# First-layer biases of the experts folded into the weights, with new places for a transpose, a load and a ranking step

## The edit

The first layer's bias is put into the weights. Since the features of a row sum to zero, the weight row of feature 0 is subtracted from every row of the first weights and of the gate's weights; feature 0 of the data is then replaced by 1, and weight row 0 by the bias. The bias matmul of `up` goes away, and the bias rows that an expert stage loads hold only the second layer's. To do this, the first weights' preparation loads a broadcast row beside each expert's weights, and subtracts it. Besides, `flip_a` of the next tile comes ahead of `down`, the high weights of the second expert stage are loaded in two parts ahead of the end of attention B and one behind it, the residual rows of the last stage are loaded one by one, and one ranking step of the last sequence stands some matmuls later.

```diff
@@ VectorE, attention A
-    tensor_scalar(hh[:, t], X[:, bt % 3, t], mvs[:, 1, t, 0:1], r2[:, t:t + 1], ALU.subtract, ALU.mult)
+    tensor_scalar(hh[:, t, 1:D], X[:, bt % 3, t, 1:D], mvs[:, 1, t, 0:1], r2[:, t:t + 1], ALU.subtract, ALU.mult)
...
-                    def norm_w1(i):
-                        e.wait_ge(d_w1s, 16 * i + 16)
-                        for kc in range(2):
-                            e.tensor_scalar(stage[:, kc], stage[:, kc], nw[:, kc:kc + 1], None, ALU.mult).then_inc(v_w1, 1)
+                    def norm_w1(i, kc):
+                        e.wait_ge(d_w1s, 32 * i + 32)
+                        e.scalar_tensor_tensor(stage[:, kc], stage[:, kc], nw[:, kc:kc + 1], share[:, 0:512], ALU.mult,
+                                               ALU.subtract).then_inc(v_w1, 1)
...
+                            if bt == 0 and hl:
+                                norm_w1(p, 0)
+                                norm_w1(p, 1)
...
-                        if bt == 0:
-                            norm_w1(p)
@@ DMA queue, attention A, first sequence
+                                e.dma_start(share[:, 0:512], w0D[k].partition_broadcast(128)).then_inc(d_w1s, 16)
+                                if i:
+                                    e.wait_ge(p_w1, 2 * i - 1)
+                                    e.dma_start(w1hD[:, j], W1h[:, j % W1_STAY].bitcast(F32)).then_inc(d_w1o, 16)
+                                    e.wait_ge(p_w1, 2 * i)
+                                    e.dma_start(w1lD[:, j], stage[:].rearrange("p a b -> p (a b)")).then_inc(d_w1o, 16)
                                     e.wait_ge(d_w1o, 32 * i)
                                 e.dma_start(stage[:].rearrange("p a b -> p (a b)"), T["w1"][:, k]).then_inc(d_w1s, 16)
...
+                            e.dma_start(W1A[0:1, 0:W1_STAY, 0].bitcast(F32), first[0][:, 0:W1_STAY]).then_inc(d_w1o, 16)
+                            e.dma_start(w1hD[0:1, :, 0:512], first[0]).then_inc(d_w1o, 16)
+                            e.dma_start(w1lD[0:1, :, 0:512], first[1]).then_inc(d_w1o, 16)
@@ TensorE, attention B, last units
-                            if p == 6 and bt:
+                            if p == 6 and bt and nx:
...
                             turn_p(u, 2)
+                            if p == 6 and bt == NB - 1:
+                                e.wait_ge(q.v_lg, bt)
+                                e.wait_ge(r_st, 9)
+                                rank(e, 1, bt - 1)
@@ TensorE, experts
-                        e.matmul(o[:], on[:, a:a + 1].broadcast_to([128, 128]), BR[:, 0:512], start=True, stop=False)
                         for kc in range(2):
...
-                            e.matmul(o[:], XTh[:, k, kc], wh, start=False, stop=False)
+                            e.matmul(o[:], XTh[:, k, kc], wh, start=kc == 0, stop=False)
                             e.matmul(o[:], XTh[:, k, kc], wl, start=False, stop=False)
                             i = e.matmul(o[:], XTl[:, k, kc], wh, start=False, stop=kc == 1)
...
+                    flip_a(0)
                     for a in range(NS):
-                        flip_a(a)
                         if a + 3 < NS:
                             flip_x(a + 3)
                         if a + 2 < NS:
                             up(a + 2)
+                        if a + 1 < NS:
+                            flip_a(a + 1)
                         down(a)
@@ GpSimd, experts
+                    for n in range(4, 8):
+                        put_ids(e, ph, BL - 1, n)
                     for a in range(NS):
                         if a + 6 < NS:
                             gather(e, ph, q, a + 6)
-                        if a < 4:
-                            put_ids(e, ph, BL - 1, a + 4)
@@ DMA queue, second expert stage
+                        for x in ((0, 2), (5, 8)):
+                            x = slice(*x)
+                            e.dma_start(flat(W1h[:, x]), w1hD[:, x]).then_inc(d_w, 16)
                         e.wait_ge(q.a_q, 2 * NU)
                         e.wait_ge(q.p_lo, 2 * NU)
-                        e.dma_start(flat(W1h[:]), w1hD).then_inc(d_w, 16)
+                        e.dma_start(flat(W1h[:, 2:5]), w1hD[:, 2:5]).then_inc(d_w, 16)
...
+                        for bt in range(NB):
+                            if bt == NB // 2:
+                                fetch_ids(e, ph, 1)
+                            e.wait_ge(f_up, T0 + (14 + 3 * bt if bt < NB // 2 else 32 + 4 * bt))
+                            e.dma_start(xr[:, bt], rDv[1][bt]).then_inc(d_xr, 16)
```

More of the change, by code:

```diff
@@ L70, in program @@
         bD = dram("bD", [2, E * 768])
+        w0D = dram("w0D", [E, 512])
         w1hD, w1lD = dram("w1hD", [128, E, 1024]), dram("w1lD", [128, E, 1024])
@@ L88, in program @@
         gb = sb("gb", [128, E])
+        nw0, gw0 = sb("nw0", [128, 1]), sb("gw0", [128, E])
         mhalf = sb("mhalf", [128, TT])
@@ L471, in attention_a @@
                 share = hh[:].rearrange("p t d -> p (t d)")
+                first_rows = share[0:E, 512:1024]
                 def turned(bt, kc):
@@ L659, in gate_logits @@
                         if bt == 0:
-                            e.wait_ge(v_gw, 1)
+                            e.wait_ge(v_gw, 4)
                         for t in range(TT):
@@ L810, in scalar @@
                     exps(1)
-                    e.wait_ge(d_b0, 16)
+                    e.wait_ge(d_b0, 32)
                     e.copy(bh[:], stage[:, 0, 0:48]).then_inc(a_bh, 1)
@@ L878, in gate_in @@
                                 e.wait_ge(q.m_h, 2 * bt)
+                            else:
+                                e.memset(hh[:, :, 0:1], 1.0)
                         for t in (2 * half, 2 * half + 1):
-                            i = e.tensor_scalar(hh[:, t], X[:, bt % 3, t], mvs[:, 1, t, 0:1], r2[:, t:t + 1], ALU.subtract,
-                                                ALU.mult)
+                            i = e.tensor_scalar(hh[:, t, 1:D], X[:, bt % 3, t, 1:D], mvs[:, 1, t, 0:1], r2[:, t:t + 1],
+                                                ALU.subtract, ALU.mult)
                         if half:
@@ L943, in gate_norm @@
                     def gate_norm():
-                        e.wait_ge(d_gw, 48)
+                        e.wait_ge(d_gw, 80)
                         e.tensor_tensor(gw[:], gw[:], nw[:].rearrange("p (k a) -> p k a", a=1).broadcast_to([128, 2, E]),
                                         ALU.mult).then_inc(v_gw, 1)
-                    def norm_w1(i):
-                        e.wait_ge(d_w1s, 16 * i + 16)
-                        for kc in range(2):
-                            e.tensor_scalar(stage[:, kc], stage[:, kc], nw[:, kc:kc + 1], None, ALU.mult).then_inc(v_w1, 1)
+                        e.tensor_scalar(gw0[:], gw0[:], nw0[:, 0:1], None, ALU.mult).then_inc(v_gw, 1)
+                        e.wait_ge(d_b0, 32)
+                        e.tensor_scalar(first_rows, first_rows, nw0[0:E, 0:1], None, ALU.mult).then_inc(v_gw, 1)
+                        e.wait_ge(v_gw, 2)
+                        e.tensor_tensor(gw[:], gw[:], gw0[:].rearrange("p (a k) -> p a k", a=1).broadcast_to([128, 2, E]),
+                                        ALU.subtract).then_inc(v_gw, 1)
+                    def norm_w1(i, kc):
+                        e.wait_ge(d_w1s, 32 * i + 32)
+                        e.scalar_tensor_tensor(stage[:, kc], stage[:, kc], nw[:, kc:kc + 1], share[:, 0:512], ALU.mult,
+                                               ALU.subtract).then_inc(v_w1, 1)
                     def between(u, s):
@@ L970, in between @@
                                 top_two(e, q, at - 48, bt - 1, lg, v8, i8, if8, dv)
-                            elif at == 55:
+                            elif at == 53:
                                 top_two(e, q, 3, bt - 1, lg, v8, i8, if8, dv)
-                            elif at == 57:
+                            elif at == 54:
                                 route(e, q, 0, bt - 1, 0)
@@ L1196, in sync @@
                             e.dma_start(gb[:], T["gate_b"].partition_broadcast(128)).then_inc(d_gw, 16)
+                            e.dma_start(nw0[:], T["norm_w"][0, 0:1].partition_broadcast(128)).then_inc(d_gw, 16)
+                            e.dma_start(gw0[:], T["gate_wT"][0, 0].partition_broadcast(128)).then_inc(d_gw, 16)
                             e.dma_start(WO[:], T["wo"][0]).then_inc(d_wo, 16)
@@ L1203, in sync @@
                     e.dma_start(stage[:, 0, 0:48], T["mlp_b"]).then_inc(d_b0, 16)
+                    e.wait_ge(p_qs, 4)
+                    e.dma_start(first_rows, T["w1"][0, :, 0:512]).then_inc(d_b0, 16)
                     e.wait_ge(a_bh, 1)
                     e.dma_start(bD[0].rearrange("(p n) -> p n", p=128), bh[:].bitcast(F32)).then_inc(d_b1, 16)
+                    e.wait_ge(v_gw, 4)
+                    e.dma_start(w0D, first_rows).then_inc(d_b1, 16)
                     e.wait_ge(v_bl, 1)
@@ L1220, in sync @@
```

(54 more changed lines are left out.)

## The program it belongs to

```python
x = x + attn_a(layernorm(x))        # 16 heads of 64, alibi, causal; x is (8, 512, 256)
x = x + ffn(layernorm(x))           # 8 experts, top 2
x = x + attn_b(layernorm(x))        # 8 heads of 128, rope, causal
x = x + ffn(layernorm(x))           # the same weights again

def ffn(x):
    h = x * rsqrt(mean(x * x) + eps) * norm_w
    logits = h @ gate_w.T + gate_b
    vals, idx = top_k(logits, 2)
    wts = softmax(vals)
    t1 = einsum('td,efd->tef', h, mlp1_w) + mlp1_b
    act = swiglu(t1)                # clipped at 7, alpha 1.702
    y = einsum('tei,edi->ted', act, mlp2_w) + mlp2_b
    return sum(take(y, idx) * wts)
```

## Where the time went without the edit

| what | value |
|---|---|
| time, median of 3 executions | 2244.84 us (2243.43 to 2253.97) |
| the profiled execution's own time, and its span | 2254.18 us, 2252.4 us |
| TensorE matmul busy | 2119.0 us, 94% |
| VectorE busy | 1530.0 us, 68% |
| ScalarE busy | 1442.0 us, 64% |
| GpSimd busy | 1293.2 us, 57% |
| chain that ended last, TensorE's share | 76% |
| granted TensorE clock, mean | 0.978 |

### Profiler output for the unedited kernel

One profiled execution on the slowest core, in us unless ns is written; L12 is line 12 of the kernel. 1 busy time (PEld: TensorE's weight loads), 2 busy tenths in 40 slices (PEclk: granted clock), 3 DMA queues, 4 the chain that ended last, 5 costly groups with the idle time before them and its releaser, 6 DMA issues.

```text
span 2252.4 us, 38399 instructions
## 1 busy us (share of the span) xinstructions
PE 2119.0 (94%) x11652; PEld 1713.2 (76%) x11652; DVE 1530.0 (68%) x4349; ACT 1442.0 (64%) x3737; POOL 1293.2 (57%) x1458
## 2 busy tenths in 40 slices
PE   7999999999999999899988999999999999799992
PEld 6677777777777777677876788788888888587882
DVE  7768686868686858367756767567676676456665
ACT  5868686868686867344444777667777676534443
POOL 4756565656555545467654646566676655456661
PEclk9999999999999999999999999999999999899996
DMA  3320000000000001434332001001010000522426
GB/s 130 132 85 29 1 29 1 29 1 29 1 29 1 20 3 48 147 97 109 108 126 67 20 10 38 29 20 48 10 38 29 1 20 13 211 71 74 166 88 243
DMA packets 55141, 132.34 MB, mean 59 GB/s; under 512 B 12257, under 2 KB 30209, under 8 KB 53921
## 3 DMA queue, kind: packets, MB, share of 16 engines
q1 hardware_dynamic: 37216, 92.58, 11.3%
q0 software_dynamic: 17728, 37.32, 6.1%
HBM read 81.51 MB, written 48.35 MB: 58 GB/s over the span
## 4 chain that ended last, share of the span: by engine, by line
PE 76%; DVE 7%; ACT 6%; issue 4%; POOL 3%; DMA 3%; another core or an unknown queue 0%; SPq 0%; DVEq 0%; ACTq 0%; POOLq 0%
PE bank L621 6%; PE bank L1431 5%; PE bank L1451 5%; PE bank L643 5%; PE bank L2141 5%; PE bank L603 4%; PE bank L1416 3%; PE bank L588 3%; PE bank L2116 3%; PE bank L2115 3%; PE bank L1331 3%; PE bank L2117 3%; PE bank L589 2%; PE bank L1333 2%; PE bank L1332 2%
## 5 line engine op out<-in xcount | busy, mean ns | idle before, releaser
L1111 POOL TENSOR_TENSOR P<-P,rc 128x128 f32<-128x128 f32 (+3 forms) x512 | 354.9, 726 | 357.6 <-DVE rc L929 357.3
L921 DVE CUSTOM_DVE_ANT_0 P<-bank,tab 128x512 f32<-128x512 f32 (+3 forms) x512 | 240.3, 485 | 117.0 <-PE bank L589 114.6
L765 ACT ACTIVATE P<-P,mn 128x128 f32<-128x128 f32 (+3 forms) x512 | 281.6, 552 | 38.5 <-DVE mn L921 34.1
L776 ACT COPY PT<-bank 128x512 f32<-128x512 f32 (+1 forms) x384 | 194.4, 516 | 98.0 <-PE bank L603 90.8
L1930 POOL TENSOR_TENSOR q<-rf,q 128x512 fp32r<-128x512 f32 x128 | 163.2, 1298 | 136.5 <-ACT q L1553 136.4
L1923 POOL TENSOR_TENSOR rf<-rp 128x512 f32<-128x512 f32 x128 | 163.8, 1280 | 134.5 <-DVE rp L1750 133.1
L603 PE MATMUL bank<-cst,P 128*128 128x128 f32 x1280 | 207.4, 277 | 14.7 <-POOL P L1111 7.5
L2191 ACT ACTIVATE sgf<-glf 128x256 f32<-128x256 f32 x142 | 59.3, 418 | 239.3 <-DVE glf L2262 239.2
L2348 POOL DMA_INDIRECT yD<-Yf,place x142 | 139.1, 980 | 125.8 <-ACT Yf L2205 110.7
L588 PE MATMUL bank<-q 128*128 128x512 f32 (+3 forms) x512 | 185.1, 372 | 9.4 <-DVE mn L921 5.1
L603 PEld LDWEIGHTS bank<-cst,P 128*128 128x128 f32 x1280 | 153.5, 141 | 42.6 <-ACT PT L776 11.4
(11 more groups left out here) (237 smaller groups left out, 5989.6 us busy)
## 6 DMA issues: line engine op xcount, KB each, us to landing
hD<-hh SPq DMA_DIRECT2D x16, 512.0 KB, 2.6
W1lf<-w1lD SPq DMA_DIRECT2D x2, 4096.0 KB, 13.2
yg<-yD SPq DMA_DIRECT2D x14, 512.0 KB, 4.6
X<-in_x SPq DMA_DIRECT2D x8, 512.0 KB, 4.6
stage<-in_w SPq DMA_DIRECT2D x8, 512.0 KB, 3.6
w1hD<-W1A SPq DMA_DIRECT2D x8, 512.0 KB, 2.6
w1lD<-stage SPq DMA_DIRECT2D x8, 512.0 KB, 3.6
rD<-xn SPq DMA_DIRECT2D x8, 512.0 KB, 2.9
```

What stands on the lines that cost most here:

```text
L765: i = e.activation(ps, ps, ACT.Exp, bias=mn[:, pb, t:t + 1], scale=-1.0, accum_out=rs[:, pb, t:t + 1])
L776: e.copy(PT[:, h % 2, PTO[cs[0]]:PTO[cs[0]] + w], bank[4 + n % 2][:, 0:w]).then_inc(q.a_pt, 1)
L921: e.tensor_tensor_reduce(out=P[:, pb, OFF[t]:OFF[t] + w], in0=score(h, t), in1=tab[:, 512 - w:512], scale=-SLOPES[h % 16], scalar=3e38, op ...
L1111: i = e.tensor_tensor(ps, ps, rc[:, h % 3, t:t + 1].broadcast_to([128, w]), ALU.mult)
```

## A guess before measuring

TensorE was taken to set the pace in the two expert layers. Gains of 31 (tiles), 10 (second expert layer's start) and 5 (activations), less 3 (first attention block), made 43 us: 2202 us, range 2182 to 2226.

## Measured

New time over old: 1.0067, so slower.

| what | before | after |
|---|---|---|
| median of 10 executions each, us | 2246.39 (2242.47 to 2253.97) | 2262.13 (2255.82 to 2270.71) |
| ratio to before, 95% interval | | 1.0067 (1.0049 to 1.0085) |
| span of the profiled execution, us | 2252.4 | 2263.5 |
| TensorE matmul busy, us | 2119.0 | 2100.6 |
| VectorE busy, us | 1530.0 | 1560.6 |

The change made the kernel slower by 0.67%, some 16 us. TensorE has less to do than before and VectorE has 30.6 us more.

A forecast was written before the change was run, and what follows sets the result against it.

The forecast's parts named there:

- the gain of the tiles: Expert layers' up projection: removed bias matmul saves 142 x 0.27 = 38 us, less 7 for GpSimd-paced tiles, leaving 31.
- the start of the second expert stage: TensorE's 8.2 us wait for bias rows there: about 7 us back, plus 3 from matmuls at the lower clock.
- The cost of the first sequence: First attention block: the extra broadcast row in the subtraction, and eight experts through one buffer, cost 3 us.
- The strongest way to slower: First attention block: in-order VectorE stands at dependent loads of eight experts, 86 us lost, about 2288 us; chance of slower 0.05.
- The 5 us for the turn of the activations: Expert layers: turning the activations earlier removes most of TensorE's 7.3 us of waits for them, say 5 us.

## Afterwards

### Why the prediction was wrong

I forecast 43 us less and the kernel took 16 us more. The main cause is a change of order on VectorE that the forecast did not price: in attention A's first sequence the weight preparation was moved ahead of the copy of the next keys, which TensorE waits for. With the preparation alone put back behind that copy, and all else as changed, the kernel took 2236.9 us, 0.53% (0.32 to 0.74%) less than the kernel before; with it ahead, 0.67% more. So the place costs 1.2%, some 27 us, and the rest of the change together makes the kernel faster, by some 12 us. That is still far from 43: two more terms of the sum were off, the gain of the tiles and the start of the second expert stage.

- **The cost of the first sequence** was the step that failed: I put 3 us on the extra loads and the longer operation, and the sequence lost 31.7. The sizes of loads and operation were not the fault. At the old place, the same operation and loads cost 3.7 us in the profile. What the forecast left out is in the diff: the call moved from the end of the unit to a place ahead of the split and copy of the keys. In each of eight units VectorE then did 2.5 us of preparation before that work instead of 0.9 us behind it, and TensorE, which had not waited there before, waited 25.5 us in eight waits. Between 20 and 192 us TensorE's mean granted clock was 0.92 in the changed kernel, 0.97 before and 0.99 with the preparation put back; how much of the 6 us beyond these waits that makes was not separated.
- **The copy itself got longer**, which no operation count shows. It took 1.28 us on average instead of 0.50, because the earlier preparation let GpSimd start its split earlier, right beside the copy. With the split held back until the copy was done, the copy took 0.48 us again and some 19 us came back. The stretch also hits the preparation: moved forward in the kernel before, without any new arithmetic, it went from 0.48 to 1.05 us, and this move alone made that kernel 1.26% slower. The average is made of two kinds of copies: those that met no split mostly took 0.42 us, and each of the 13 that began during one of GpSimd's two split instructions ended 0.28 us behind that instruction, after up to 2.46 us. In one unit the second copy began at 103.87 us, GpSimd's 2.40 us subtraction ended at 106.04, and the copy at 106.32. The Trainium skill's page "SBUF — State Buffer", section "SBUF: two separate sides", states that VectorE and GpSimd share a pair of ports as an exclusive lock: of a GpSimd instruction and a VectorE operation that runs in a two-port mode, or has two inputs in SBUF while GpSimd reads there, the one that starts first keeps the pair for its whole instruction, and the other blocks. The trace agrees for the copies, which ended behind GpSimd's instruction while its subtraction kept its 2.4 us; in which mode they ran no row shows.
- **The strongest way to slower** that I named was VectorE standing at the loads, with 86 us. That sequence did turn the result, but not so: the preparation waited 0.0 us for its loads. The danger was seen in the right stretch and given the wrong cause, and a chance of 0.05.
- **The gain of the tiles** had the right mechanism and too large a size. I counted 0.27 us for the removed matmul in each of 142 tiles, and took off 7 us for tiles that other engines pace, which left 31. TensorE-paced tiles went from 3.02 to 2.81 us, 0.21 each. With the bias matmul alone left out of the kernel before, the two stages gained 5.1 and 7.0 us, 12.1 in all, and the time fell by 0.56%. So of 142 x 0.21 = 30 us some 18 did not come, where I had taken off 7 for tiles that TensorE does not pace. In the changed kernel's first stage even tiles 29 to 57 gained only 0.10 us each.
- **The 10 us at the second expert stage's start** did not come, and the wait there was longer instead. I took the 8.2 us of wait for the bias rows to be the tail of one 4 MB load that began too late, and added 3 us for matmuls at the lower clock behind it. In both kernels the rows are issued behind about 10 MB of weights, and land 37.4 us (before) and 38.4 us (after) after the first weight load was issued: parting one load moved neither the bytes nor the rows' place behind them. TensorE's wait for the rows was 11.0 us in the changed kernel, and 12.1 and 15.5 us in two variants of it that differ only in the first sequence; it was 8.2 us in the kernel before, and 2.2 and 3.7 us in two variants of that with the load in one part. These are single executions, but the two sets do not overlap. The matmuls behind the wait again started 0.43 us apart, as before, where later ones of their kind start 0.23 apart. Whether the rows' place, the parts or something else sets the wait was not tried.
- **The 5 us for the turn of the activations** were not measured alone, but the record leaves room for them: the wait for it (7.3 us before, 7.8 us with the bias matmul alone left out) is gone from TensorE's list, and the changed kernel's stages gained 8.0 and 11.7 us, 19.7 in all, 7.6 more than the matmul alone gave. Other parts of the change act there too. In the changed kernel 23.3 us of waits for which the profile shows no releaser stand ahead of the first matmul of `up`, 11.0 of them the wait for the bias rows.

What stays open: from the last tile of the first expert stage to the first of the second it took 4.6 us longer in the changed kernel. Of this, 2.8 us are the longer wait for the bias rows just told. The other 1.8 us may come of one standstill inside attention B, some 240 us behind the first expert stage, at which VectorE, ScalarE and TensorE are idle together in the changed kernel: it lasted 3.3 us for TensorE before, 6.8 us after and 6.4 us in the kernel without the bias matmul, where attention B was no longer than before (803.3 us against 804.2, the start of the second stage included). Its cause was not found.

### What to carry to other kernels

When a diff moves an operation on an engine that works in order, first ask which other engine waits for what now stands behind it, and count the move by that wait; the length of the operation comes second. Then ask what the neighbour engine will run at the new time: an operation on VectorE that no line of the diff touches took 2.6 times as long on average, because one copy of each pair stood until GpSimd's subtraction, which had slid beside it, was done. Look at the single instructions before you call an operation slower: a mean can be made of short ones and held ones. And a gain of TensorE holds only for the tiles that it paces. The distances of the tiles' starts before the change give an upper bound: of the 140 distances inside the two stages, some 100 stood at 3.02 us, 100 x 0.21 = 21 us, and leaving out the matmul gave 12.

### What the runs showed of the hardware

- A 64x512 copy on VectorE within SBUF takes 0.42 us beside an idle GpSimd. All 13 copies that began during one of GpSimd's 128x1024 split instructions (a copy of 1.03 us, a subtraction of 2.4 us) ended 0.28 us behind it and took 0.49 to 2.46 us, and so did all 13 with the preparation moved in the kernel before; the subtraction itself took 2.38 us in place of 2.40. Beside GpSimd's scaling of four tiles a 128x512 multiplication by a column went from 0.48 to 1.05 us on average, and a 128x512 multiply-and-subtract of two tiles from 0.75 to 1.30.
- The second 128x512 matmul of a tile's up projection begins 0.32 us behind the first, which follows transposes, and the others 0.22 to 0.24 us apart. With the first one taken away the next inherits its 0.32 us (2143.09 to 2143.41 us), so that a removed matmul saves the short distance.
- Two loads of 8 KB each, issued behind about 10 MB of weight loads, took 20.2 us to land in the changed kernel's profile; four of 8 and 16 KB took 15.2 us in that of the kernel before.
